# A selective-scan mixer and quantized FFN: states summed by accumulated f32 transposes, dBu made in two row tiles

### What is the reference?

```python
# u: silu of a causal 4-tap convolution of in_proj(ctx); B, C, dt: projections of u
def step(state, inp):                       # state (b, d, n), one step per l
    d, b, c, u = inp
    dA = jnp.exp(d[..., None] * A)
    state = state * dA + (d * u)[..., None] * b[:, None, :]     # (d*u)*b is dBu
    y = jnp.einsum('bdn,bn->bd', state, c)                      # the sum over states
    return (state, y)
y = y + D[None, :, None] * x                # x is u here
y = y * silu(z)                             # z: layernorm of the block's input, read as (b, d, l)
x = x + jnp.swapaxes(y, 1, 2)               # y is added transposed
# FFN, per row: bitlinear(rms_norm, 8-bit rows, ternary w1) -> silu -> gelu -> layer_norm -> bitlinear(w2)
x = x + ffn(layernorm(x))
```

### What was edited?

Three things are done, and the tables that place the work are written anew around them.

- sum_states: the states become the stationary operand of f32 transposes that accumulate in PSUM, so the sum comes out turned, with time on the partitions. Both channel halves go to one bank and are gated together once per batch; silu(z) is turned instead of y (turn_z, copy_z), and the gated rows are added to x from SBUF.
- scale_b: each product has 64 of the 128 rows, in two row tiles; the diagonal blocks of B are 64 wide. A unit is eight products of 128 columns, in two lots of four (scale_b, scale_rest), and the second lot waits for the first. In a lot the two row tiles write to different banks.
- The buffers follow: diagB is half as large, silu(z) is kept turned, and the output of the squares uses the space of the taps.

The core of the diff:

```diff
@@ -20,6 +20,7 @@
 AX = mybir.AxisListType
 
 P = 128
+HP = P // 2
 NB, L, D = 4, 256, 256
 DM = 128
 NS, R, TAPS = 16, 8, 4
@@ -49,151 +50,152 @@
...
-    "amax2:2 gain:3",
-    "bn2:4 scales2:2 amax2:3 gate:6",
-    "scales2:3",
-    "bn2:5 gain:4 x1:6 gate:7 x1:7 ln1:3 res:0 quant1:3 res:1 amax2:4 scales2:4 gain:5 amax2:5 res:2 "
-    "bn2:6 scales2:5 gain:6 res:3 amax2:6 bn2:7 scales2:6 gain:7 quant2:6 res:4 amax2:7 scales2:7 res:5 "
-    "quant2:7 res:6 res:7",
...
+    "bn2:4 bn2:5 gain:3 amax2:2 gate:6 gate:7 res:0 x1:6 x1:7 ln1:3 scales2:2 quant1:3 amax2:3 scales2:3 "
+    "gain:4 gain:5 bn2:6 amax2:4 res:1 gain:6 scales2:4 amax2:5 res:2 scales2:5 bn2:7 gain:7 res:3 "
+    "amax2:6 scales2:6 amax2:7 quant2:6 scales2:7 res:4 quant2:7 res:5 res:6 res:7",
 )
 SCALAR_AT = (
-    "silu_u:1",
-    "",
-    "copy_xd:1 sum_weights:0",
-    "dt_bias:1",
-    "copy_half:1",
-    "dt_exp:1 silu_u:2",
-    "silu_z:0 copy_xd:2 silu_z:1",
-    "copy_du:1 dt_bias:2 silu_z:2 dt_exp:2",
...
+    "silu_z:0 silu_u:1",
+    "",
+    "copy_xd:1",
+    "dt_bias:1 sum_weights:0 dt_exp:1",
+    "sum_weights:1 copy_half:1",
+    "",
+    "copy_z:0 silu_z:1 copy_du:1 silu_u:2 copy_z:1",
+    "",
+    "",
+    "",
+    "scale_weights:0 copy_xd:2 dt_bias:2 dt_exp:2",
+    "",
+    "silu_u:3 copy_xd:3 silu_z:2",
+    "",
+    "",
+    "copy_du:2",
+    "dt_bias:3 scale_weights:1 copy_z:2",
+    "",
+    "",
+    "",
+    "",
+    "copy_q1:0 dt_exp:3",
+    "silu:0 silu_z:3 gelu:0 silu:1 gelu:1 norm:0",
...
+    "copy_q1:2 gelu:3 silu:4 norm:2 scale2:1 silu:5 gelu:4 gelu:5 copy_q2:0 norm:3 square:2 square:3 "
+    "copy_q2:1 scale2:2 norm:4 norm:5 scale2:3 copy_q1:3 silu:6 gelu:6 square:4 silu:7 square:5 "
+    "copy_q2:2 gelu:7 scale2:4 copy_q2:3 square:6 scale2:5 copy_q2:4 square:7 scale2:6 copy_q2:5 "
+    "scale2:7 copy_q2:6 copy_q2:7",
...
+    "scale_b:1 xdbl:1 scale_rest:1 dtraw:1 scale_b:2 scale_rest:2 turn_half:1",
+    "convolve:2 scale_b:3 wsum:0 scale_rest:3 turn_z:0 scale_b:4",
+    "scale_rest:4",
+    "turn_du:1 scale_b:5 scale_rest:5 turn_z:1 scale_b:6 b_cols:1",
+    "scale_b:7 scale_rest:6 scale_rest:7",
...
-        siluz = sb("siluz", [P, HALVES, NB, L])
+        siluz = sb("siluz", [P, HALVES, L])
+        siluzT = sb("siluzT", [P, NB, TPB, D])
...
-        diagB = sb("diagB", [P, 2, TPB, NS, P])
+        diagB = sb("diagB", [P, 2, TPB, NS, HP])
+        id_two = sb("id_two", [P, HP])
...
-        yg = sb("yg", [P, 2, L])
+        yg = sb("yg", [P, TPB, D])
...
-        yacc = bank(0)[:, 0:L]
+        yT = bank(0).rearrange("p (t d) -> p t d", t=TPB)
         head = bank(1)
-        mm2, yT = head[:, 0:D], head[:, D:2 * D]
+        mm2 = head[:, 0:D]
...
+            def scale_tiles(k, turn):
+
+                b, h, ng = where(k)
+                o = slot(k).rearrange("p (n t r l) -> p n t r l", n=SG, t=TPB, r=2)
+                for t in range(TPB):
+                    for r in range(2):
+                        rows, i = slice(r * HP, (r + 1) * HP), SG // 2 * (r ^ turn)
+                        n = slice(SG * ng + i, SG * ng + i + SG // 2)
+                        mm = nc.tensor.matmul(o[:, i:i + SG // 2, t, r, :], dtuT[rows, b % 2, h, t, :],
+                                              diagB[rows, b % 2, t, n, :], start=True, stop=True)
+                return mm
+
             def scale_b(k):
 
                 b, h, ng = where(k)
@@ -467,13 +493,11 @@
                     pe.wait_ge(diagB_done, GROUPS * b + ng + 1)
                 if ng == 0:
                     pe.wait_ge(du_copied, b + 2 if b else h + 1)
-                o = slot(k).rearrange("p (n t l) -> p n t l", n=SG, t=TPB)
-                for i in range(0, SG, 2):
-                    n = SG * ng + i
-                    for t in range(TPB):
-                        mm = nc.tensor.matmul(o[:, i:i + 2, t, :], dtuT[:, b % 2, h, t, :], diagB[:, b % 2, t, n:n + 2, :],
-                                              start=True, stop=True)
-                mm.then_inc(dbu_done, 1)
+                scale_tiles(k, 0).then_inc(dbu_half, 1)
+
+            def scale_rest(k):
+                pe.wait_ge(dbu_half, k + 1)
+                scale_tiles(k, 1).then_inc(dbu_done, 1)
 
             def sum_states(k):
                 b, h, ng = where(k)
@@ -481,14 +505,19 @@
                     if k == 0:
                         pe.wait_ge(diag_D_done, HALVES)
                         pe.wait_ge(u_ready, 2)
-                    else:
-                        pe.wait_ge(gate_step, k // GROUPS)
+                    elif h == 0:
+                        pe.wait_ge(gate_step, TPB * b)
                     pe.wait_ge(u_ready, b + 1)
-                    nc.tensor.matmul(yacc, diag_D[:, h, :], u[:, h, b, :], start=True, stop=False)
+                    for t in range(TPB):
+                        nc.tensor.matmul(yT[:, t, h * P:(h + 1) * P], u[:, h, b, t * P:(t + 1) * P], diag_D[:, h, :],
+                                         start=h == 0 and t == 0, stop=False)
                 pe.wait_ge(prod_done, k + 1)
                 for i in range(SG):
-                    mm = nc.tensor.matmul(yacc, id_f[:, :], st[:, k % ST_RING, i * L:(i + 1) * L], start=False,
-                                          stop=ng == GROUPS - 1 and i == SG - 1)
+                    for t in range(TPB):
+                        o = i * L + t * P
+                        mm = nc.tensor.matmul(yT[:, t, h * P:(h + 1) * P], st[:, k % ST_RING, o:o + P], id_f[:, :],
+                                              is_transpose=True, start=False,
+                                              stop=h == 1 and ng == GROUPS - 1 and i == SG - 1 and t == TPB - 1)
                 mm.then_inc(summed, 1)
 
...
-            def turn_y(g):
-                take("head", x1_half, g + 1)
-                pe.wait_ge(gate_step, g + 1)
-                for i in range(TPB):
-                    mm = nc.tensor.transpose(yT[:, i * P:(i + 1) * P], yg[:, g % 2, i * P:(i + 1) * P], id_f[:, :])
-                mm.then_inc(y_turned, 1)
+            def turn_z(b):
+                take("head", zT_done, b + 1)
+                pe.wait_ge(z_ready, HALVES * (b + 1))
+                for t in range(TPB):
+                    for h in range(HALVES):
+                        mm = nc.tensor.transpose(head[:, t * D + h * P:t * D + (h + 1) * P],
+                                                 siluz[:, h, t * P:(t + 1) * P], id_f[:, :])
+                mm.then_inc(z_turned, 1)
 
...
+            def copy_z(b):
+                act.wait_ge(z_turned, b + 1)
+                nc.scalar.activation(siluzT[:, b].rearrange("p t d -> p (t d)"), head, ACT.Copy).then_inc(zT_done, 1)
+
             def silu_z(b):
                 act.wait_ge(z_small, 4)
+                if b:
+                    act.wait_ge(z_turned, b)
                 for h in range(HALVES):
                     j = h * NB + b
-                    nc.scalar.activation(siluz[:, h, b, :], x_nat[:, h, b, :], ACT.Silu,
+                    nc.scalar.activation(siluz[:, h, :], x_nat[:, h, b, :], ACT.Silu,
                                          bias=zr[:, 3, j:j + 1], scale=zr[:, 1, j:j + 1]).then_inc(z_ready, 1)
 
...
-                tt(diagB[:, b % 2, :, n, :], id_f[:, :].unsqueeze(1).unsqueeze(1).to_broadcast([P, TPB, SG, P]),
-                   b_cols_of(b)[:, :, n].unsqueeze(3).to_broadcast([P, TPB, SG, P]), ALU.mult).then_inc(diagB_done, 1)
+                tt(diagB[:, b % 2, :, n, :], id_two[:, :].unsqueeze(1).unsqueeze(1).to_broadcast([P, TPB, SG, HP]),
+                   b_cols_of(b)[:, :, n].unsqueeze(3).to_broadcast([P, TPB, SG, HP]), ALU.mult).then_inc(diagB_done, 1)
...
-            def gate(g):
-                b, h = g // 2, g % 2
-                dve.wait_ge(summed, GROUPS * (g + 1))
-                dve.wait_ge(z_ready, HALVES * (b + 1))
-                if g >= 2:
-                    dve.wait_ge(y_turned, g - 1)
-                tt(yg[:, g % 2, :], yacc, siluz[:, h, b, :], ALU.mult).then_inc(gate_step, 1)
-
-            def add_x1(g):
-                b, h = g // 2, g % 2
-                dve.wait_ge(y_turned, g + 1)
-                tt(x_nat[:, :, b, h * P:(h + 1) * P], x_nat[:, :, b, h * P:(h + 1) * P],
-                   yT.rearrange("p (t d) -> p t d", t=TPB), ALU.add).then_inc(x1_half, 1)
+            def gate(i):
+                b, t = i // TPB, i % TPB
+                dve.wait_ge(summed, UPB * (b + 1))
+                dve.wait_ge(zT_done, b + 1)
+                if i >= TPB:
+                    dve.wait_ge(x1_half, i - TPB + 1)
+                tt(yg[:, t, :], yT[:, t, :], siluzT[:, b, t, :], ALU.mult).then_inc(gate_step, 1)
+
+            def add_x1(i):
+                b, t = i // TPB, i % TPB
+                dve.wait_ge(gate_step, i + 1)
+                tt(x_nat[:, t, b, :], x_nat[:, t, b, :], yg[:, t, :], ALU.add).then_inc(x1_half, 1)
 
...
+            tt(id_two[:, :], id_f[:, 0:HP], id_f[:, HP:P], ALU.add).then_inc(id_two_done, 1)
```

(144 more changed lines are left out.)

### What does the profiler show before the change?

How to read it: one execution, slowest core, us unless ns; L and a number is a source line. 1 busy time by engine, 2 the same in 40 slices (tenths; PEclk the granted TensorE clock), 3 DMA queues, 4 the chain that set the end, 5 groups by cost and what they waited for, 6 DMA issues and landing times.

```text
span 229.6 us, 2849 instructions
## 1 busy us (share of the span) xinstructions
PE 193.3 (84%) x886; PEld 146.0 (64%) x886; DVE 189.1 (82%) x266; ACT 175.3 (76%) x269; POOL 144.9 (63%) x142
## 2 busy tenths in 40 slices
PE   3298989989999999999999999939999965892472
PEld 2076668768777898786867877828865753341351
DVE  0985897989999999986999979799999658746861
ACT  2164969988970898897959989996988955779751
POOL 0040037834772976601969099999599998968871
PEclk9999999999999999999999999997999999599569
DMA  6639930004040005410000204300000000100011
GB/s 186 227 85 383 421 144 6 0 0 166 26 178 0 0 0 174 139 58 0 3 0 3 93 6 150 121 0 0 0 0 0 3 0 0 47 23 1 24 46 49
DMA packets 7135, 15.85 MB, mean 69 GB/s; under 512 B 904, under 2 KB 4432, under 8 KB 6992
## 3 DMA queue, kind: packets, MB, share of 16 engines
q1 hardware_dynamic: 6528, 14.90, 18.4%
q10 hardware_dynamic: 592, 0.77, 1.2%
HBM read 14.56 MB, written 1.11 MB: 68 GB/s over the span
## 4 chain that ended last, share of the span: by engine, by line
PE 27%; DVE 21%; POOL 19%; ACT 19%; issue 10%; DMA 1%; POOLq 0%; DVEq 0%; ACTq 0%
POOL st L753 9%; DVE st L909 8%; PE ps L490 6%; ACT dA L613 6%; PE ps L474 6%; PE ps L405 4%; ACT L707 3%; PE ps L527 2%; POOL sm L780 2%; POOL w_raw L789 2%; ACT L689 2%; ACT siluz L689 2%; DVE diagB L894 2%; PE ps L424 1%; DVE sp_mask L856 1%
## 5 line engine op out<-in xcount | busy, mean ns | idle before, releaser
L753 POOL TENSOR_TENSOR st<-st,bc 128x1024 f32<-128x1024 f32 x32 | 75.7, 2374 | 42.7 <-DVE st L909 42.4
L909 DVE TENSOR_TENSOR_SCAN st<-dA,ps 128x1024 f32<-128x1024 f32 x32 | 72.4, 2275 | 3.0 <-PE ps L474 1.6
L474 PE MATMUL ps<-diagB,dtuT 128*128 128x256 f32 x256 | 62.5, 390 | 1.5 <-DVE dtuT L902 0.6
L490 PE MATMUL ps<-st,id_f 128*128 128x256 f32 x256 | 59.7, 381 | 2.3 <-POOL st L753 2.3
L474 PEld LDWEIGHTS ps<-diagB,dtuT 128*128 128x128 f32 x256 | 48.0, 194 | 11.7 <-issue 3.3
L490 PEld LDWEIGHTS ps<-st,id_f 128*128 128x128 f32 x256 | 48.0, 190 | 10.1 <-POOL st L753 3.9
L613 ACT ACTIVATE dA<-dt,negA 128x255 f32<-128x255 f32 x128 | 53.0, 495 | 0.1
L894 DVE TENSOR_TENSOR diagB<-id_f,ps 128x1024 f32<-128x1024 f32 x16 | 18.8, 1202 | 1.5 <-PE ps L424 1.5
L789 POOL TENSOR_TENSOR w_raw<-w_raw,rows_sb 128x1024 f32<-128x1024 f32 x6 | 14.1, 2354 | 7.2 <-DVE w_raw L1002 7.2
L527 PE MATMUL ps<-rows_sb,diag 128*128 128x512 f32 x32 | 17.2, 662 | 0.4 <-ACT w_raw L646 0.4
L984 DVE BATCH_NORM_STATS2 stats<-w_raw 128x6 f32<-128x512 f32 x16 | 10.3, 683 | 6.0 <-ACT w_raw L650 6.0
(11 more groups left out here) (120 smaller groups left out, 295.2 us busy)
## 6 DMA issues: line engine op xcount, KB each, us to landing
bc<-spread SPq DMA_DIRECT2D x16, 512.0 KB, 3.6
rows_sb<-rows SPq DMA_DIRECT2D x1, 1664.0 KB, 14.3
x_nat<-x SPq DMA_DIRECT2D x2, 512.0 KB, 7.3
w_raw<-w1T SPq DMA_DIRECT2D x1, 1024.0 KB, 9.0
w_raw<-w2T SPq DMA_DIRECT2D x1, 1024.0 KB, 11.0
out<-res SPq DMA_DIRECT2D x8, 128.0 KB, 1.7
taps_sb<-taps ACTq DMA_DIRECT2D x1, 512.0 KB, 4.9
ctx_sb<-ctxT SPq DMA_DIRECT2D x1, 384.0 KB, 5.5
```

What stands on the lines that cost most here:

```text
L474: mm = nc.tensor.matmul(o[:, i:i + 2, t, :], dtuT[:, b % 2, h, t, :], diagB[:, b % 2, t, n:n + 2, :], start=True, stop=True)
L490: mm = nc.tensor.matmul(yacc, id_f[:, :], st[:, k % ST_RING, i * L:(i + 1) * L], start=False, stop=ng == GROUPS - 1 and i == SG - 1)
L753: tt(s, s, bc[:, ng].rearrange("p s l -> p (s l)"), ALU.mult).then_inc(prod_done, 1)
L909: nc.vector.tensor_tensor_scan(st[:, k % ST_RING, :], dA[:, k % DA_RING, :], slot(k), 0.0, ALU.mult, ALU.add).then_inc(scanned, 1)
```

### How long did it take before?

| | |
|---|---|
| time, median of 3 runs | 230.39 us (228.88 to 230.66) |
| the profiled execution: time, span | 231.39 us, 229.6 us |
| TensorE busy | 193.3 us (84%), weight loads 146.0 us |
| VectorE busy | 189.1 us (82%) |
| ScalarE busy | 175.3 us (76%) |
| GpSimd busy | 144.9 us (63%) |
| mean granted TensorE clock | 0.955 |
| unit loop, first dBu product to start of the last unit's sum | 23.0 to 187.4 us |

### Did it help?

New time over old: 0.9208, so faster.

The changed kernel took 211.44 us (210.79 to 213.28) beside 230.15 us for the kernel before, a ratio of 0.9208 with a 95% interval of 0.9137 to 0.9278. The profiled execution took 211.12 us, with a span of 209.3 us.

What follows compares the result with a forecast made beforehand. The prediction took TensorE to stop being the loop's limit and VectorE to set the pace. From 230.4 us it took 16 for the earlier loop end and added 6 for the stretch behind: about 220 us, range 210 to 229.

Steps and rivals of the forecast that it cites:

- TensorE is full in the loop, and its cheaper work ends that: Unit loop: TensorE, busy 20.0 of 20 us, falls from 193 us to 140 to 166 and stops being the limit.
- Eight transposes cost 0.88 us a unit instead of 1.73, 27 us less of TensorE: State sums: eight f32 transposes replace four f32 products, 0.85 us less on each of 32 units, 27 us of TensorE.
- Row tiles save up to 27 us of TensorE: dBu products: if the two row tiles overlap, 1.95 us a unit about halves, up to 27 us more; otherwise nothing.
- VectorE then sets the pace; its builds give 9.6 us: Unit loop: VectorE becomes the limit; its 16 diagonal builds of 1202 ns halve, 9.6 us less.
- Gate and add keep their size: VectorE's gate and add: their size was claimed to stay the same.
- About ten table loads go, 13 us: ScalarE: the new order groups Silu work, so about ten table loads of 1.28 us go, 13 us.
- The loop ends 16 us earlier: Unit loop: 9.6 us of VectorE's work go and about 6 move behind it; end near 171 instead of 187.4.
- 155 us of work in the loop: VectorE in the unit loop before the change: about 155 us of work, from 23 us to the last sum at 187.4.
- What follows the loop grows by 5 to 8 us: Stretch behind the loop, 40 us before: gets moved work, ScalarE 48 us against 34, and grows by 5 to 8 us.
- The rival, a lower clock inside the loop: Unit loop: TensorE's clock falls, row tiles do not overlap, the longer stretch behind eats the rest: 234 us; slower 0.07.

### Why was the prediction right in its direction and too small in its size?

The forecast was 220 us, the kernel took 211.4: inside the range of 210 to 229, near its lower end, with a gain almost twice the one forecast. The main cause of the 18.7 us (230.15 to 211.44 us) is that TensorE, busy 154.5 of the 164.4 us of the unit loop, stopped being its limit, and that VectorE had less to do and could follow. The f32 transposes in place of f32 products are the largest part: with ordinary products put back in their place, and nothing else, the kernel took 225.3 us. The half-size diagonals are the other: full rows and full diagonals put back alone gave 219.0 us, and full rows with builds of the small size 211.8 us. With both parts put back and the new order kept the kernel took 231.5 us against 230.9 us before, so the order alone gave nothing measurable.

- "TensorE is full in the loop, and its cheaper work ends that": held. It was busy 94% of the loop before, 88% after, 95% with the product sums and 96% with both parts undone.
- "Eight transposes cost 0.88 us a unit instead of 1.73, 27 us less of TensorE": held nearly. Two units' transposes ran in 1.97 us, 0.99 us each, and the busy time of the sums fell by 23.9 us (59.7 to 35.8).
- "Row tiles save up to 27 us of TensorE": mis-sized, and off the path. dBu's busy time fell by 15.5 us (62.5 to 47.0), and a unit ran in 1.30 us, not in half of 1.95. The second lot of four waits for the first; whether that wait is what keeps the tiles from a full overlap is not shown. With products of full rows but VectorE's builds kept small, the kernel took 211.8 us, 0.4 us more than with row tiles, which is within the spread of both. Without them TensorE is busy 93% of the loop, and it still does not set the time. The Trainium skill, TensorEngine Tiling (Array Packing), section "Gotcha 1: PSUM Pressure", says that row tiles can't access one PSUM bank at the same time; the kernel's two lots with a wait between them keep to that, and what it would do otherwise was not tried.
- "VectorE then sets the pace; its builds give 9.6 us": held, but it doesn't set it alone. The builds fell by 8.5 us (18.8 to 10.3), and building them twice, 10.8 us of work, cost 9.1 us. Ten more table loads of ScalarE, 12.8 us, placed in front of exponentials cost 10.6 us, though ScalarE was busy only 87% of the loop. So the chain from ScalarE to VectorE is near the limit with VectorE; by which waits is open.
- "Gate and add keep their size": the gate did (3.3 to 3.0 us), the add did not. Eight adds took 3.2 us with one input in PSUM and take 5.4 us with both in SBUF, where some of them met a GpSimd instruction.
- "About ten table loads go, 13 us": held (35 to 24, 14.1 us).
- "The loop ends 16 us earlier": this is the step that failed in size; it ended 25.9 us earlier. I took 15.6 us of work off VectorE (9.6 for the builds, 6 that moved behind the loop), left its idle time as it was, and gave the relief of TensorE no term. With both parts put back and the order kept, the loop ended only 5.1 us earlier than before, which answers to my 6. The two parts together gave the other 20.7 us, where I had 9.6. Putting the products back in the sums alone made the loop 15.3 us longer: VectorE's work in it grew by 4.3 us, its idle time from 10.5 to 21.5 us, and its scans waited 9.3 us for dBu instead of 2.1. So a full TensorE held up VectorE, and that is what the sum left out.
- The forecast also took VectorE to have 155 us of work in the loop; the trace has 149.2 us. In all this work fell by 21.2 us (to 128.0) and the idle time by 4.7 us (15.2 to 10.5). Beside the builds and what moved behind the loop, some operations of the same shape became shorter, mostly because they no longer waited for a GpSimd instruction: five masks from 4.6 to 1.8 us, five predicated copies from 5.1 to 3.1, two weight clips from 3.8 to 2.4. The copies and clips were as short with both parts put back, so their share comes from the order.
- "What follows the loop grows by 5 to 8 us": held, 5.6 us. So 230 - 26 + 6 = 210, where I had written 220.
- The rival, a lower clock inside the loop: it came, 0.93 after against 0.99, with a TensorE that had gaps, but it did not set the time. The loop with full rows and small builds ran at 0.99 and was no shorter.

### What carries over to other kernels?

Where TensorE sums or turns f32 tiles by products with the identity, an accumulating transpose does the same in about 0.6 of the time (0.99 us against 1.73 us for a 128 x 1024 tile here), if the turned layout can be used. Where four engines share a loop and several are nearly full, price a change on each engine separately by adding the same work back: here 18.6 us of dBu on TensorE were worth 0.4 us and 8.6 us of builds on VectorE were worth 7.1 us, inside one and the same edit. What an engine's work costs depends on how full it is: 30.7 us more of sums, which brought TensorE back to 95% of the loop, cost 13.9 us. A new order alone gave nothing while TensorE was full.

### What did the runs show of the hardware?

Several of VectorE's f32 operations on SBUF waited here for a running GpSimd instruction: masks, weight clips, a predicated copy, and adds with both inputs in SBUF. Two masks of the same 128 x 256 shape; before, on the timeline (start us, us):

```profile
28.57 2.36 POOL L753 TENSOR_TENSOR st<-st,bc 128x1024 f32<-128x1024 f32 x1 [11.20 <-DVE st L909]
29.45 1.63 DVE L856 TENSOR_SCALAR sp_mask<-sp_e 128x256 f32<-128x256 f32 x1
```

and after, with no GpSimd product running:

```profile
22.56 0.28 DVE L896 TENSOR_SCALAR sp_mask<-sp_e 128x256 f32<-128x256 f32 x1
```

The first ended at 31.08 us, 0.15 us after the GpSimd product (28.57 + 2.36 = 30.93 us); the second took 0.28 us. The same was seen with a weight clip of 128 x 2048: 2.55 us beside a GpSimd product, 1.23 and 1.22 us alone. An add of 128 x 256 with both inputs in SBUF took 2.06 us beside a product in the kernel with both parts put back, and ended 0.28 us after it; alone it took 0.42 us. With one input in PSUM, as in the kernel before, it took 0.39 us in the middle of a product:

```profile
112.40 2.36 POOL L753 TENSOR_TENSOR st<-st,bc 128x1024 f32<-128x1024 f32 x1
...
113.43 0.39 DVE L931 TENSOR_TENSOR x_nat<-x_nat,ps 128x256 f32<-128x256 f32 x1
```

The Trainium skill, SBUF — State Buffer, section "SBUF: two separate sides", describes the port pair of VectorE and GpSimd as "an exclusive lock, not a bandwidth split"; the trace agrees, with 1.63 us against 0.28 us. The scans, which also have one input in PSUM, are not touched: the 32 of the changed kernel took 2259 to 2287 ns.

A switch of ScalarE's table cost its own 1283 ns and next to nothing around it. From the chain of the kernel before:

```profile
22.55 0.47 ACT cv L579
23.04 1.28 ACT L707
24.33 1.71 ACT dA L613 x4
```

The load begins 0.02 us after the Silu before it ends, and the exponentials 0.01 us after the load. Of the 34 loads of that kernel behind its first, 31 were followed by the next instruction within 0.02 us. The Trainium skill, ScalarE: Activation LUTs, section "What ACT_TABLE_LOAD costs", gives 1283 ns and a drain of about 1380 ns on top for a switch to a different set; the first agrees with the trace, the second is not in it. The ten added loads, which load the set that is already there, took 1283 ns each too.
